# Idle products at the start, and another division of the work in the tail of a decoder layer

## The diff under test

At the start VectorE clears a tile, and TensorE runs 13 products of it as soon as it is cleared, then 8 of the identity once that has landed, where it ran 2 of the identity before the first transposes. In the tail the middle tap of batch 1's odd slices is a product on ScalarE and an addition on GpSimd. The pieces of batch 1 are turned into four banks instead of two. The second half of batch 0 is scaled by GpSimd in two quarters. ScalarE rounds both halves of batch 0 and the first half of batch 1 (in two quarters), VectorE rounds the second half of batch 1. The order of some steps changes with it: ScalarE's last pass over the second weights is split in two and comes earlier, VectorE copies the row of scales of batch 1, and the last products take batch 0 first.

```diff
 # self-attention, vector(dve)
         def start():
+            nc.vector.memset(prob[:, 0, 0:P], 0.0).then_inc(idle_made, 1)
             statistics(0)
 # self-attention, tensor(pe)
-        pe.wait_ge(ident_loaded, 16)
...
-        def keep_busy(times):
+        def keep_busy(times, of):
 
             for _ in range(times):
-                mm(t_bank[1][:, 0:P], ident[:, :], ident[:, :], start=True, stop=True)
+                mm(t_bank[1][:, 0:P], of, of, start=True, stop=True)
 
         def start():
-            keep_busy(2)
+            pe.wait_ge(idle_made, 1)
+            keep_busy(13, prob[:, 0, 0:P])
+            pe.wait_ge(ident_loaded, 16)
+            keep_busy(8, ident[:, :])
             transpose_xn(0)
-            keep_busy(2)
+            keep_busy(2, ident[:, :])
 # feed-forward
-    top_banks, row2_bank = core.turned, core.y
+    top_banks = [[core.turned[u % 2] for u in range(PIECES)]] * (B - 1) + [core.turned + core.pair]
+    row2_bank = core.y
 # gpsimd(pool)
+        def add_middle(u):
+
+            f = 2 * u + 1
+            pool.wait_ge(middle_done, u + 1)
+            pool.wait_ge(tap_done[0].sem, tap_done[0].after(LAST, u + 1))
+            nc.gpsimd.tensor_tensor(act_out[:, LAST, f, :], act_out[:, LAST, f, :], middle[u],
+                                    ALU.add).then_inc(tap_done[1].sem, 1)
+
+        def scale_quarter(q):
+
+            at = slice(2 * q, 2 * q + 2)
+            if q == 2:
+                pool.wait_ge(row2_done.sem, row2_done.after(0, 1))
+                pool.wait_ge(pieces_turned.sem, pieces_turned.after(0, PIECES))
+            nc.gpsimd.tensor_tensor(act_out[:, 0, at, :], act_out[:, 0, at, :],
+                                    row2[0][:, :].unsqueeze(1).to_broadcast([P, 2, T]),
+                                    ALU.mult).then_inc(scaled_pool_done, 1)
 # scalar(act)
+        def middle_tap(u):
+
+            f = 2 * u + 1
+            act.wait_ge(h_done.sem, h_done.after(LAST, u + 1))
+            nc.scalar.activation(middle[u], h[:, f, 1:T + 1], ACT.Copy,
+                                 scale=taps[:, 1, f:f + 1]).then_inc(middle_done, 1)
...
-        def round_act(b, half):
-
-            at = slice(NF // 2 * half, NF // 2 * half + NF // 2)
-            act.wait_ge(scaled_done.sem, scaled_done.after(b, half + 1))
+        def round_act(b, part):
+
+            if b == 0:
+                at = slice(NF // 2 * part, NF // 2 * part + NF // 2)
+            else:
+                at = slice(2 * part, 2 * part + 2)
+            if b == 0 and part == 1:
+                act.wait_ge(scaled_pool_done, 2)
+            else:
+                act.wait_ge(scaled_done.sem, b + part + 1)
 # vector(dve)
-            for k in (1, 2):
+            for k in ((1, 2) if b < LAST else (2,)):
...
-        def round_act(b, half):
+        def round_last():
 
-            at = slice(NF // 2 * half, NF // 2 * half + NF // 2)
-            dve.wait_ge(scaled_done.sem, scaled_done.after(b, half + 1))
-            nc.vector.tensor_scalar(flat(hq[:, b, at, :]), flat(act_out[:, b, at, :]), ROUND, ROUND, ALU.add,
-                                    ALU.subtract).then_inc(hq_done[b], 1)
+            at = slice(NF // 2, NF)
+            dve.wait_ge(scaled_done.sem, 4)
+            nc.vector.tensor_scalar(flat(hq[:, LAST, at, :]), flat(act_out[:, LAST, at, :]), ROUND, ROUND, ALU.add,
+                                    ALU.subtract).then_inc(hq_late, 1)
 # tensor(pe), turn_pieces
+            elif b == B - 1 and u >= 2:
+
+                pe.wait_ge(h_done.sem, h_done.after(b, u + 1))
 # the list of GpSimd
-            for u in range(4):
-                first_tap(1, u)
+            first_tap(1, 0)
+            first_tap(1, 1)
+            add_middle(0)
+            first_tap(1, 2)
+            add_middle(1)
+            first_tap(1, 3)
+            add_middle(2)
+            add_middle(3)
+            scale_quarter(2)
+            scale_quarter(3)
 # the list of ScalarE
-            for f in (0, 1, 2, 3, 4, 6, 5):
-                silu(0, f)
+            silu(0, 0)
+            silu(0, 1)
+            finish_weights(1, first_half)
+            silu(0, 2)
+            silu(0, 3)
+            silu(0, 4)
+            finish_weights(1, second_half)
+            silu(0, 6)
+            silu(0, 5)
             copy_row1(1)
             copy_xt(1)
             silu(0, 7)
-            finish_weights(1, slice(0, 2048))
-            for f in range(4):
-                silu(1, f)
+            middle_tap(0)
+            middle_tap(1)
+            silu(1, 0)
+            middle_tap(2)
+            silu(1, 1)
+            silu(1, 2)
+            middle_tap(3)
             copy_row2(0)
-            for f in range(4, 8):
+            for f in range(3, 8):
                 silu(1, f)
             round_act(0, 0)
-            copy_row2(1)
             round_act(0, 1)
+            round_act(1, 0)
+            round_act(1, 1)
 # the list of VectorE
             largest(0, 2)
-            other_taps(1, 0)
             scale_h(1, 2)
             largest(0, 3)
             scales(0)
+            other_taps(1, 0)
+            scale_h(1, 3)
             other_taps(1, 1)
-            scale_h(1, 3)
+            scale_act(0, slice(0, 4))
             other_taps(1, 2)
-            scale_act(0, 0)
+            largest(1, 0)
             other_taps(1, 3)
-            largest(1, 0)
             largest(1, 1)
-            scale_act(0, 1)
             largest(1, 2)
             largest(1, 3)
             scales(1)
-            scale_act(1, 0)
-            round_act(1, 0)
-            scale_act(1, 1)
-            round_act(1, 1)
+            copy_row2(1)
+            scale_act(1, slice(0, 2))
+            scale_act(1, slice(2, 4))
+            scale_act(1, slice(4, 8))
+            round_last()
 # the list of TensorE
             second_product(0, 0)
+            second_product(0, 1)
             second_product(1, 0)
-            second_product(0, 1)
             second_product(1, 1)
```

More of the change, by code:

```diff
@@ L213, in self_attention @@
     bf16_made = sem("bf16_made")
+    idle_made = sem("idle_made")
     stats_step = count("stats_step", 2)
@@ L1361, in feed_forward @@
     F = 1024
+    LAST = B - 1
     NF = F // P
@@ L1406, in feed_forward @@
     x_out = sb("x_out", [P, B, TT, D])
+    middle = [x_out[:, u // TT, u % TT, :] for u in range(PIECES)]
     h_banks, conv_bank = [core.pair[0:1]] * (B - 1) + [core.pair], core.score
@@ L1451, in feed_forward @@
     top2_done = count("top2_done", 1)
+    middle_done = sem("middle_done")
+    scaled_pool_done, hq_late = sem("scaled_pool_done"), sem("hq_late")
     row2_ready = count("row2_ready", 1)
@@ L1528, in first_tap @@
                                     ALU.mult, ALU.add).then_inc(tap_done[0].sem, 1)
-        return constants, diagonal, round_weights, reciprocal_deviation, first_tap
+        def add_middle(u):
[12 more added lines that the diff above has]
+                                    ALU.mult).then_inc(scaled_pool_done, 1)
+        return constants, diagonal, round_weights, reciprocal_deviation, first_tap, add_middle, scale_quarter
     def scalar(act):
@@ L1585, in silu @@
                 nc.scalar.activation(act_out[:, b, f, :], act_out[:, b, f, :], ACT.Silu).then_inc(silu_done.sem, 1)
-        def round_act(b, half):
-            at = slice(NF // 2 * half, NF // 2 * half + NF // 2)
-            act.wait_ge(scaled_done.sem, scaled_done.after(b, half + 1))
+        def round_act(b, part):
[7 more added lines that the diff above has]
+                act.wait_ge(scaled_done.sem, b + part + 1)
             nc.scalar.activation(flat(act_out[:, b, at, :]), flat(act_out[:, b, at, :]), ACT.Identity,
                                  bias=plus_round[:, 0:1]).then_inc(shifted_act_done.sem, 1)
-            act.wait_ge(shifted_act_done.sem, shifted_act_done.after(b, half + 1))
+            act.wait_ge(shifted_act_done.sem, shifted_act_done.after(b, part + 1))
             nc.scalar.activation(flat(hq[:, b, at, :]), flat(act_out[:, b, at, :]), ACT.Identity,
                                  bias=minus_round[:, 0:1]).then_inc(hq_done[b], 1)
-        return sum_weights, finish_weights, load_silu, copy_xt, copy_row1, copy_row2, silu, round_act
+        return (sum_weights, finish_weights, load_silu, copy_xt, copy_row1, middle_tap, copy_row2, silu,
+                round_act)
     def vector(dve):
@@ L1695, in largest @@
             dve.wait_ge(pieces_turned.sem, pieces_turned.after(b, u + 1))
-            nc.vector.tensor_reduce(piece_top[:, b, :, u], top_banks[u % 2][:, :].rearrange("p (t c) -> p t c", t=TT),
+            nc.vector.tensor_reduce(piece_top[:, b, :, u], top_banks[b][u][:, :].rearrange("p (t c) -> p t c", t=TT),
                                     axis=AX.X, op=ALU.max,
@@ L1711, in scales, with copy_row2, scale_act @@
                                     ALU.mult).then_inc(top2_done.sem, 1)
-        def scale_act(b, half):
```

(36 more changed lines are left out.)

## What the kernel has to compute

```python
x = x + self_attention(layernorm(x))       # 16 heads, rope, causal, 256 tokens
x = x + cross_attention(layernorm(x), ctx) # 16 heads of 16
x = x + ffn(layernorm(x))

def bit_linear(x, w):                      # both operands rounded to few levels
    return einsum('bsd,hd->bsh', act_quant(x), weight_quant(w))
def act_quant(x):                          # per token: 127 / largest |x|
    scale = 127.0 / jnp.clip(jnp.max(jnp.abs(x), axis=-1, keepdims=True), 1e-05)
    return jnp.clip(jnp.round(x * scale), -128, 127) / scale
def ffn(x):                                # 256 -> 1024 -> 256
    h = bit_linear(x, w1)
    h = depthwise_conv1d(h, conv_w, conv_b)   # 3 taps along the tokens
    return bit_linear(silu(h), w2)
```

## Where the time went without the edit

| | |
|---|---|
| median of 3 runs | 218.65 us (216.93 to 219.18) |
| the profiled execution | 220.13 us, its span 218.3 us |
| spans of the cores | 212.8 to 218.3 us |
| TensorE busy | 196.1 us (90%) |
| VectorE busy | 157.3 us (72%) |
| ScalarE busy | 133.9 us (61%) |
| GpSimd busy | 119.6 us (55%) |

### Its profile

How to read it: one execution, slowest core, us unless ns; L and a number is a source line. 1 busy time by engine, 2 the same in 40 slices (tenths; PEclk the granted TensorE clock), 3 DMA queues, 4 the chain that set the end, 5 groups by cost and what they waited for, 6 DMA issues and landing times.

```text
span 218.3 us, 4392 instructions; the slowest of 8 cores (212.8 to 218.3 us)
## 1 busy us (share of the span) xinstructions
PE 196.1 (90%) x1426; PEld 150.1 (69%) x1426; DVE 157.3 (72%) x406; ACT 133.9 (61%) x405; POOL 119.6 (55%) x210
## 2 busy tenths in 40 slices
PE   2798999999999999999999899799877999989690
PEld 1677467766776688777877787678556666868580
DVE  1169847997889437878448888646979578899972
ACT  2100335666457776879676989966989485465540
POOL 1228437775469438755554879566998745122000
PEclk9999999999999999999999999799997699999999
DMA  5874952584033297100000282000000000000003
GB/s 134 194 250 118 234 133 50 119 235 103 6 72 74 56 199 210 48 2 3 0 3 0 15 288 90 0 5 0 3 0 0 0 5 0 0 0 5 0 0 99
DMA packets 13063, 15.01 MB, mean 69 GB/s; under 512 B 2672, under 2 KB 9584, under 8 KB 13040
## 3 DMA queue, kind: packets, MB, share of 16 engines
q1 hardware_dynamic: 12848, 14.46, 25.5%
q10 hardware_dynamic: 192, 0.26, 0.5%
HBM read 10.00 MB, written 0.52 MB: 48 GB/s over the span
## 4 chain that ended last, share of the span: by engine, by line
PE 65%; DVE 19%; ACT 7%; issue 4%; POOL 2%; DMA 1%; DVEq 0%; POOLq 0%; ACTq 0%
PE out_bank L632 7%; PE pair L632 6%; PE turned L681 5%; PE score L667 4%; PE y L697 4%; PE turned L1270 4%; ACT x_prob L1042 3%; PE out_bank L601 3%; DVE x_nmax L1129 2%; PE y L1286 2%; PE out_bank L603 2%; PE out_bank L602 2%; PE pair L667 2%; PE pair L1177 2%; DVE f_piece_top L1696 2%
## 5 line engine op out<-in xcount | busy, mean ns | idle before, releaser
L945 POOL TENSOR_SCALAR x_prob<-x_prob,x_rden 128x256 f32<-128x256 f32 x64 | 32.1, 515 | 16.4 <-DVE x_rden L1134 16.4
L372 POOL TENSOR_TENSOR s_rotated<-s_straight,s_crossed 128x512 f32<-128x512 f32 x16 | 20.4, 1277 | 19.4 <-DVE s_crossed L516 19.3
L380 POOL TENSOR_SCALAR s_prob<-s_prob,s_rden 128x128 f32<-128x128 f32 x32 | 18.5, 580 | 17.6 <-DVE s_rden L551 17.5
L1270 PE MATMUL turned<-ident,x_prob 128*128 128x128 f32 x128 | 21.7, 298 | 3.7 <-POOL x_prob L945 2.1
L1042 ACT ACTIVATE x_prob<-score,x_nmax 128x256 f32<-128x256 f32 x44 | 20.8, 487 | 4.7 <-DVE x_nmax L1129 4.7
L440 ACT ACTIVATE s_prob<-score,s_nmax 128x128 f32<-128x128 f32 x21 | 7.8, 373 | 23.7 <-DVE s_nmax L545 23.7
L1270 PEld LDWEIGHTS turned<-ident,x_prob 128*128 128x128 f32 x128 | 14.4, 147 | 10.5 <-POOL x_prob L945 5.2
L545 DVE TENSOR_REDUCE s_nmax<-score 128x1 f32<-128x128 f32 (+1 forms) x42 | 12.8, 346 | 6.9 <-PE score L670 6.8
L632 PE MATMUL out_bank<-s_xt,s_wqk 128*128 128x256 f32 x64 | 17.3, 418 | 0.0
L632 PE MATMUL pair<-s_xt,s_wqk 128*128 128x256 f32 x64 | 15.8, 391 | 0.8 <-DVE s_crossed L516 0.7
L1129 DVE TENSOR_REDUCE x_nmax<-score 128x2 f32<-128x512 f32 x22 | 14.9, 679 | 1.6 <-PE pair L1254 1.6
(11 more groups left out here) (220 smaller groups left out, 625.4 us busy)
## 6 DMA issues: line engine op xcount, KB each, us to landing
s_kq<-s_rotated SPq DMA_DIRECT2D x60, 64.0 KB, 2.0
s_wqk<-a_w_qk SPq DMA_DIRECT2D x8, 256.0 KB, 6.7
f_w_in<-f_w SPq DMA_DIRECT2D x2, 1024.0 KB, 8.7
s_wv<-a_w_v SPq DMA_DIRECT2D x2, 512.0 KB, 7.5
x<-x SPq DMA_DIRECT2D x2, 256.0 KB, 5.2
x<-a_w_o SPq DMA_DIRECT2D x1, 512.0 KB, 5.7
s_stage<-a_w_o SPq DMA_DIRECT2D x1, 512.0 KB, 7.1
x_prob<-c_w_k SPq DMA_DIRECT2D x1, 512.0 KB, 3.9
```

The costliest lines, as they stand in the source:

```text
L372: nc.gpsimd.tensor_tensor(rotated[:, g % 2, :, n % 2, :], straight[:, n % 2, :, :], crossed[:, n % 2, :, :], ALU.add).then_inc(rotated_don ...
L380: nc.gpsimd.tensor_scalar(pr[:, 0:P], pr[:, 0:P], rden[:, h % 4, 0:1], 1.0, ALU.mult, ALU.mult)
L945: last = nc.gpsimd.tensor_scalar(pr, pr, rden[:, h % 4, q:q + 1], 1.0, ALU.mult, ALU.mult)
L1270: last = nc.tensor.transpose(t_bank[h % 2][:, T * k + P * q:T * k + P * q + P], prob[:, h % 4, T * q + P * k:T * q + P * k + P], ident[:, :])
```

## On the chip

Run time went down by 0.71%.

The changed kernel takes 216.57 us (median of 15 runs, 216.19 to 233.46) against 218.66 for the kernel before. The ratio is 0.9929, with a 95% interval of 0.9903 to 0.9955. That is a gain of 0.71%, or 1.55 us, with 1.0 to 2.1 us inside the interval; the two medians over all runs differ by 2.1. In what follows, runs with a disturbed die are left out, and where every run of a kernel had one, only its other cores are used.

A forecast was written before the change was run, and what follows sets the result against it. The prediction took TensorE's low clock to bound the start, and VectorE up to the maxima, then ScalarE's rounding, to bound the tail: 218.65 - 1.8 - 1.1 = 215.75 us, predicted as 215.8, range 213.9 to 217.8.

The forecast's parts named there:

- a gain of over 1%: Whole kernel: faster by over 1%, given chance 0.64.
- the case that was given 0.32: Whole kernel: time within 1% of the kernel before, chance 0.32.
- The forecast's worst case: Late weights hold the earlier projections and late GpSimd delays ScalarE's rounding: both gains lost, a microsecond added, 219.5 us.
- TensorE runs at the lower clock until about 12 us, and idle products lift it earlier: Start: steady work from about 1 to 6.6 us saves 0.5 us on transposes, 1.9 and 0.3 on two projections.
- I carry 1.8 us: Start: the gain counted after some loss to VectorE's wait for rope tables and TensorE's wait for banks.
- the likely brake: Start: VectorE needs the rope tables, scaled by GpSimd from 9.17 to 10.01 us, so some of the saving is lost.
- The maxima end near 205.4 instead of 207.2: Tail: VectorE loses four 0.4 us taps, a 1.21 us half scaling and the bank hand-over, so batch 1's maxima end earlier.
- ScalarE ends its last Silu no earlier: Tail: ScalarE gains four taps of 0.47 us and its last Silu still ends near 203.5 us.
- a gain of 1.1: Tail: batch 1's sixteen products end near 212.2 us, against 213.3 before.
- ScalarE's rounding binds: Tail after the maxima: four passes of 1.15 us and four of about 0.6 are 7.0 us, to 210.5.
- GpSimd's two quarters: Tail: GpSimd's scaling of two quarters, 1.27 us each, should be just in time for the second rounding.

## Review

### Why the prediction was right in its range, and where its steps failed

The prediction was 215.8 us (213.9 to 217.8), with a gain of over 1% as the likeliest case. The change took 216.57, a gain of 0.71%, so the case that was given 0.32 came in. The direction was right; the gain is about half of the 2.9 us forecast. The forecast's worst case, both gains lost and a microsecond added, comes to 219.65 us by its own terms and not to the 219.5 it gave; it did not happen.

**The main cause.** By medians over the cores the change gives 1.16 us at the start (first scores at 21.29 us instead of 22.45), 0.20 in the last part of the tail (26.73 instead of 26.93) and 0.24 in the stores after it (2.25 instead of 2.49). The sum is 1.60, the measured gain 1.55; it leaves out 1.29 us that the middle loses on the median core, for a reason given at the end of this section, so the close match is partly luck. The slowest core of each profile has that loss in both kernels: from the first scores to the last statistics it took 164.7 us before and 164.4 after. With the start changed alone the first scores came at 21.40 and the tail stayed at 26.93; with the tail changed alone they came at 22.43 and the tail took 26.73. So what the change brought is mainly the warm start, by the parts; by the total it is not shown, as the start alone was timed twice only (216.56 and 217.83 us). In the tail the maxima came 0.92 us earlier, and all but 0.20 of that was held up by ScalarE's rounding: with batch 1 rounded on VectorE alone the last part fell to 25.86.

**"TensorE runs at the lower clock until about 12 us, and idle products lift it earlier": right.** In the profile before the pace rose at 10.6 to 13.0 us, where each core's record of a granted clock of 1.00 begins, in the one after at 4.2 to 6.6. The projection's products started 0.43 us apart before that point and 0.22 after it. The first eight projection products took 3.75 us on the slowest core in the timeline (3.67 in its chain) and take 1.97. The Trainium skill names two states, 1.2 GHz idle and 2.4 GHz busy (TensorE: Matmul & The Clock Gate, "What's actually happening"). The trace agrees: its granted clock reads 0.50 or 1.00 in these executions, and the same products take half the time after the rise.

**"I carry 1.8 us" at the start: too much, it was 1.16.** Two things were missed. The products had been costed on one core, where the pace rose latest: from the first projection product to the first rope step that core took 3.89 us, the median core 3.61 and the best 2.97, all against 2.11 on seven of eight cores after. And the 21 products last too long: transposes queue behind them, 0.34 us on the slowest core and 1.5 us on another, so that the projection began at 9.02 us instead of 8.84, where an earlier start had been forecast. With six products less it began at 8.50 and the first scores came at 20.88 (median of four cores). The rope tables, which had been named as the likely brake, held one core of eight.

**"The maxima end near 205.4 instead of 207.2": half right.** They came 0.92 us earlier after the statistics, not 1.8.

**"ScalarE ends its last Silu no earlier": it ended 0.72 us later.** In the terms of the forecast this is where the tail's gain went. The forecast had ScalarE's rounding start where it had started before, take 7.0 us, and leave a gain of 1.1. It started 0.72 later and took 7.18; 1.1 less 0.72 and 0.18 is 0.2, the 0.20 that was measured. The last Silu waits for VectorE's last tap, and VectorE's two-operand steps were stretched by GpSimd's beside them: the half-batch scaling from 1.22 to 1.70 us, two taps from about 0.5 to 0.95 and 0.89. With GpSimd's scaling put back on VectorE the last of these taps took 0.47 and the Silu came 0.42 earlier; with the additions taken away instead, GpSimd's scaling slid beside VectorE's and that took 2.30. The forecast had priced no step by what runs beside it. The single rows tell who waits. GpSimd's first addition began 0.11 us before VectorE's scaling and took its usual 0.73; the scaling took 0.48 more than alone; the second addition, begun during the scaling, took 1.71. With the middle taps back on VectorE, the GpSimd quarter that began 0.23 us before VectorE's scaling took 1.44, and the one that began during it 2.24. So of two long steps the one that began later is held. The Trainium skill says that a VectorE instruction with two SBUF inputs contends with a GpSimd instruction that reads SBUF, and calls the port pair that they share an exclusive lock (SBUF — State Buffer, "Who interferes with whom"). The trace agrees, with the 0.73 and 1.71 us above.

**"ScalarE's rounding binds": right.** ScalarE's four passes over half a batch and four over a quarter were put at 7.0 us and took 7.18. They started 0.72 later, and the end of rounding came only 0.81 us earlier than before (24.21 us after the statistics against 25.02). TensorE then had all 16 products of batch 1 left, as forecast, where before it had 8, so the last output tile gained 0.20. With batch 1 rounded on VectorE alone, and nothing else changed, the last part took 25.86 us instead of 26.73, although the last Silu came as late as in the changed kernel. That experiment shows that this division of the rounding costs 0.87 us. It is near the 0.9 that was missing against the forecast by chance, as the forecast had counted ScalarE's rounding in. GpSimd's two quarters were in time: they ended 1.4 us before the second rounding began.

**Not forecast: the stores, 0.24 us.** The products of batch 0 come first now, so its two output tiles are stored over 2 us ahead of the others; with the tail changed alone the median is the same 2.26. The stores' median landing was 2.5 to 2.9 us on three of the cores before and 1.9 on the others; after, it is 1.8. On those three cores the stores took 3.57 to 4.24 us. Such long ones were also seen on two of eight cores with the tail changed alone (3.87 and 3.99), and on none of the 44 cores profiled with 15 or 21 idle products at the start (2.57 at most), so they went with the start and not with the tail. Between the slowest cores of the two profiles they make 1.95 of 3.2 us. On the slowest core they can weigh as much as the start, and why they come and go stays open.

**Not forecast: a short stretch at half clock.** Near 138 us TensorE is busy only about half of two microseconds, in both kernels. In the changed kernel the granted clock then often falls to a half for 3.4 us, which costs 1.3 us. Judged by the mean clock of each core (0.990 to 0.992, or 0.975 to 0.976), 61 of 96 cores show it after and 19 of 96 before; with the start alone 12 of 16, with the tail alone 2 of 8, with six idle products less 6 of 26. The mean clock is not a sure sign, as a few profiled cores with such a mean had their stretch elsewhere. It cancels the start's gain on the median core. It costs the metric little, because the metric is the slowest core: before, in 8 of 12 runs that core already had both stretches of half clock (mean clock 0.975 or 0.976) and a span of 216.6 to 218.3 us; after, the slowest spans are 214.0 to 215.6, at 0.992, 0.984 or 0.976.

The profiles show what it goes with: the time from the rise of a core's granted clock at the start to its first score product. With idle products at the start, all 27 cores where that was 15.6 to 16.8 us have the stretch, and none of the 17 where it was 15.5 or less, or 16.85 or more. With the start as before, it is there on the three cores where that time was 9.5 to 9.8 us and on none of the 13 where it was 10.1 or more. On all 27 the clock fell 133.1 us after it had risen, on the three 126.3. With six idle products less the time was 14.3 to 15.0 us on the four cores, outside that range, and none had the stretch. This is a sorting of cores and not an experiment: no run changed the sparse place near 138 us itself or moved the rise of the clock alone.

### What to carry to other kernels

Idle products ahead of the first real ones pay while the engine would wait anyway: count them so that they end before the first input on every core, as each one beyond that stands in the queue (15 instead of 21 brought the first scores 0.40 us forward here). Work moved off the engine that sets the pace has to be costed where it lands: here one VectorE step of 0.69 us became 2.74 us of ScalarE's passes at the very end, and VectorE's two-operand steps were held by GpSimd's (1.70 us for 1.22), which made ScalarE start 0.72 us late. With eight cores, look at the spread over the cores too: a gain on the median core and one on the slowest core are different numbers.

### What the runs showed of the hardware

- Two-operand steps of VectorE and GpSimd side by side: 128x1024 scaling 1.22 us with GpSimd idle, 1.70 beside its additions, 2.30 beside its scaling; a 128x256 tap 0.47 to 0.48 alone, 0.89 to 1.48 beside it. GpSimd's 128x256 addition took 0.73 us when it had begun first and 1.71 when VectorE's scaling had; its 128x512 scaling 1.45 and 2.24.
- A sparse microsecond or two of TensorE can be followed by 3.4 us of half clock on some cores and by none on others of the same run, with the same instructions: after 1.09 us busy of the two from 136 to 138 the clock fell on core 6, after 0.63 of the two from 137 to 139 it stayed on core 0, and in the kernel before it stayed on core 6 although TensorE then rested a whole microsecond. What sorts the cores is when their clock had risen: the fall came 133.1 us after the rise on each of 27 cores that had it with idle products at the start, and cores whose rise lay earlier or later against the same work had none.
- 15 idle products, issued from 1.04 us on, were enough for the full pace of the first projection (1.97 us), as were 21. The clock rose at 3.9 to 7.3 us on 40 cores with 21, at 5.9 to 6.7 on four cores with 15, and at 10.6 to 13.0 on the eight of the kernel before.
